# Depthwise convolution levels of a focal modulation layer, split by column parity instead of by channel pair

## The edit

Of the 64 rows of a banded matrix, 32 used to be a second channel; now they are the other column parity of the same channel. A partition is then channel half, column parity and row, and the free dimension has channel (32), image (4) and half column (16). A product takes two neighbouring columns to two neighbouring columns, so the levels need 3, 3 and 5 offsets instead of 3, 5 and 7, each with 64 columns (4 images, 16 half columns) instead of 128. The numbers of products are 1,408 and 960. Contexts, gates and queries are made already split by parity from operands with a stride of two, the context stays in PSUM and is transposed from there in four pieces, the queries come out as image pairs of one parity, and the residual input is rearranged by GpSimd and four DMAs between SBUF tiles. The sum of the lines for the global context is finished by TensorE instead of a transpose and a reduction on VectorE. Small buffers of the first layer now lie in the space of the bands, whose content is 11.5 MB instead of 7.7 MB. The core of the diff:

```diff
-CQ = C // W4
-LINE = BH * CQ * W
-
-
-PAD = KERNELS[-1] // 2
-WP = W + 2 * PAD
+CQ = C // 2
+U = W // 2
+N4 = NS * BH
+LINE = N4 * U
+
+
+REACH = tuple((kk // 2 + 1) // 2 for kk in KERNELS)
+PAD = max(REACH)
+WP = U + 2 * PAD
 PAIR = C
-LINED = NS * CQ * BH * WP
-
-
-
-BAND = tuple(C * kk for kk in KERNELS)
+LINED = CQ * N4 * WP
+
+
+
+BAND = tuple(C * (2 * reach + 1) for reach in REACH)
...
-STEPS = ((0, 0, 2), (1, 0, 2), (0, 2, 4), (1, 2, 4), (2, 0, 2), (3, 0, 2), (2, 2, 3), (3, 2, 3), (2, 3, 4), (3, 3, 4))
+STEPS = ((0, 0, 4), (1, 0, 4), (0, 4, 8), (1, 4, 8), (2, 0, 4), (3, 0, 4), (2, 4, 6), (3, 4, 6), (2, 6, 8), (3, 6, 8))
...
-        LINEV = BANDS[:, LINED_AT:LINED_AT + LINED].rearrange("p (s m w) -> p s m w", s=NS, w=WP)
+        LINEV = BANDS[:, LINED_AT:LINED_AT + LINED].rearrange("p (c n u) -> p c n u", n=N4, u=WP)
...
+            sp.wait_ge(sem("xb_ready"), NS)
+            for g in range(BH):
+                for t in range(2):
+                    images = XBP.rearrange("p (s g) n -> p s g n", g=BH)[C * t:C * (t + 1), :, g, :]
+                    sp.dma_start(images, XB2[C * g:C * (g + 1), :, t, :]).then_inc(sem("xbp_loaded"), 16)
...
-                    nc.scalar.activation(CTXC(s)[:, HALF * (n % 2):HALF * (n % 2 + 1)], ps[:, n, :], ACT.Identity,
-                                         bias=BC[:, CXB:CXB + 1]).then_inc(sem("ctx_out"), 1)
+                    nc.scalar.activation(ps[:, n, :], ps[:, n, :], ACT.Identity, bias=BC[:, CXB:CXB + 1]
+                                         ).then_inc(sem("ctx_out"), 1)
 
             def queries(s):
-                for n in (2 * s, 2 * s + 1):
-                    act.wait_ge(sem("q_mm"), n + 1)
-                    nc.scalar.activation(QT(s)[:, HALF * (n % 2):HALF * (n % 2 + 1)], ps[:, 6 + n % 2, :],
-                                         ACT.Identity, bias=BC[:, QB:QB + 1]).then_inc(sem("q_out"), 1)
+                act.wait_ge(sem("q_mm"), s + 1)
+                nc.scalar.activation(QT(s), unit(3), ACT.Identity, bias=BC[:, QB:QB + 1]).then_inc(sem("q_out"), 1)
...
-                dve.wait_ge(sem("ctx_out"), 2 * s + 2)
-                nc.vector.transpose(LINEV[:, s].rearrange("p m w -> p w m")[:, PAD:PAD + W, :],
-                                    CTXC(s).rearrange("p (h w) -> p w h", h=H)).then_inc(sem("lin_ready"), 1)
+            for n in range(N4):
+                dve.wait_ge(sem("ctx_out"), n + 1)
+                nc.vector.transpose(LINEV[:, :, n, PAD:PAD + U].rearrange("p c u -> p u c"), by_column(ps[:, n, :])
+                                    ).then_inc(sem("lin_ready"), 1)
             dve.wait_ge(sem("grow_ready"), 1)
-
-            grow = GROW.rearrange("p (h w) -> p w h", h=H)
-            link(nc.vector.transpose(GATES.rearrange("p (m w) -> p w m", w=W), grow))
-
-            def gated(l, channels, to, slots=range(NS)):
-
-                for s in slots:
-                    v = lined(CT2, channels)[:, s] if l == 2 else inner(channels)[:, s].rearrange(
-                        "p (c g) w -> p c g w", g=BH)
-                    ins = TT(lined(to, channels)[:, s], v, spread_gates(l, s, channels), ALU.mult)
+            link(nc.vector.transpose(GATES.rearrange("p (m u) -> p u m", u=U), by_column(GROW)))
...
+                return TT(lined(to, channels)[:, :, images], v[:, :, images], spread_gates(l, channels, images), ALU.mult)
+
+            def gated_across(channels, to):
+                v, f = inner(channels), spread_gates(1, channels)
+                for r in range(2):
+                    here, there = slice(PAIR * r, PAIR * (r + 1)), slice(PAIR * (1 - r), PAIR * (2 - r))
+                    ins = TT(lined(to, channels)[there], v[here], f[here], ALU.mult)
...
+                return nc.vector.tensor_reduce(LS[:, N4 * channels.start:N4 * channels.stop].rearrange("p (c n) -> p c n", n=N4),
+                                               lined(CT2, channels), AX.X, ALU.add)
...
-                for n, g in halves(s):
-                    mm(ps[:, n, :], WT[:, WCTX, :], g).then_inc(sem("ctx_mm"), 1)
+                for g in range(BH):
+                    image = slice(C * g, C * (g + 1))
+                    for a in range(W4):
+                        at = C * g + CQ * (a // 2)
+                        last = mm(ps[quarter[a], BH * s + g, :], WT[image, WCTX, at:at + CQ], parity(G4(s), a % 2)[image])
+                    last.then_inc(sem("ctx_mm"), 1)
...
+                for a in range(W4):
+                    last = mm(ps[quarter[a], 4, :], WT[:, WGA + s, H * a:H * (a + 1)], parity(G4(s), a % 2), s == 0, s == 1)
...
+                    for t in range(2):
+                        last = mm(ps[C * t:C * (t + 1), 6 + g, :], WT[image, WQ, image], parity(G4(s), t)[image])
+                last.then_inc(sem("q_mm"), 1)
...
             def conv(l, i, lo, hi, banks):
-                kk = KERNELS[l]
+                reach = REACH[l]
                 for c in range(lo, hi):
-                    for t in range(kk):
-                        at = PAD - kk // 2 + t
+                    for d in range(-reach, reach + 1):
                         for r in range(2):
                             rows = slice(PAIR * r, PAIR * (r + 1))
                             for odd in range(2):
-                                ch = 4 * (2 * i + odd) + c
-                                band = bands_of(l, range(ch, ch + 1))[rows, C * t:C * (t + 1)]
-                                v = LINEV[rows, :, BH * ch:BH * (ch + 1), at:at + W]
+                                ch = 8 * (2 * i + odd) + c
+                                at = BAND_AT[l] + ch * BAND[l] + C * (d + reach)
                                 to = 1 - r if odd else r
-                                o = ps[PAIR * to:PAIR * (to + 1), banks + odd, :].rearrange(
-                                    "p (s c g w) -> p s c g w", s=NS, c=4, g=BH)[:, :, c]
-                                last = mm(o, band, v, t == 0, t == kk - 1)
+                                o = ps[PAIR * to:PAIR * (to + 1), banks + odd, LINE * c:LINE * (c + 1)].rearrange(
+                                    "p (n u) -> p n u", u=U)
+                                last = mm(o, BANDS[rows, at:at + C], LINEV[rows, ch, :, PAD + d:PAD + d + U],
+                                          d == -reach, d == reach)
                 last.then_inc(sem(f"conv_mm{l}"), 1)
...
+                    for r in range(2):
+                        rows = slice(PAIR * r, PAIR * (r + 1))
+                        lines = LS[rows, :].rearrange("p (c n) -> p c n", n=N4)[:, :, BH * s + g]
+                        last = mm(ps[quarter[2 * g + r], 0, s:s + 1], lines, ones[rows, 0:1])
+            last.then_inc(sem("gsum_mm"), 1)
```

More of the change, by code:

```diff
@@ L134, in build, with early @@
         DIAG, SHIFT = GWH, GMASK
[L135 to L138, removed]
+        used = [0]
+        def early(n):
+            used[0] += n
+            return BANDS[:, used[0] - n:used[0]]
+        P1 = early(WB * 2 * H).rearrange("p (k m) -> p k m", k=WB)
+        P3 = early(WB * 2 * H).rearrange("p (k m) -> p k m", k=WB)
+        XOWN = early(CHUNK)
+        PAIRS = early(4 * P).rearrange("p (r n) -> p r n", r=2)
+        R64 = early(4 * P).rearrange("p (r n) -> p r n", r=2)
+        RBT = early(4 * P).rearrange("p (r n) -> p r n", r=2)
+        CTB = early(4 * P).rearrange("p (r n) -> p r n", r=2)
+        SUMA = early(2 * WB * 32).rearrange("p (r n) -> p r n", r=2)
+        CTC = early(2 * P)
+        VAR0, LNV, MSQ0 = early(P), early(P), early(P)
+        MEAN0 = early(2 * P).rearrange("p (r n) -> p r n", r=2)
+        BATCH1 = early(XCH * C + 1)
         ones = sb("ones", [P, P])
@@ L230, in build, with parity, chunk, by_column @@
         XO = [places(6)[:, HALF * i:HALF * (i + 1)] for i in range(4)]
[L231 to L236, removed]
+        CSQ = [places(1)[:, HALF * i:HALF * (i + 1)] for i in range(4)]
+        RS = [XBS[:, i // 2, HALF * (i % 2):HALF * (i % 2 + 1)] for i in range(4)]
+        def parity(v, t):
+            return v.rearrange("p (n t) -> p n t", t=2)[:, :, t]
+        def chunk(v, n):
+            return v[:, HALF * n:HALF * (n + 1)]
+        def by_column(v):
+            return v.rearrange("p (h u) -> p u h", u=U)
         def two_banks(n):
             return ps[:, 2 * (n % 2):2 * (n % 2) + 2, 0:HALF // 2]
-        def square(v):
-            return v.rearrange("p (h w) -> p h w", h=H)
         OT = [places(0)[:, HALF * i:HALF * (i + 1)] for i in range(4)]
@@ L249, in bands_of, with channels_of, spread_gates @@
             return BANDS[:, at:at + len(channels) * BAND[l]]
-        LINEV = BANDS[:, LINED_AT:LINED_AT + LINED].rearrange("p (s m w) -> p s m w", s=NS, w=WP)
+        LINEV = BANDS[:, LINED_AT:LINED_AT + LINED].rearrange("p (c n u) -> p c n u", n=N4, u=WP)
         def inner(channels):
[L255 to L261, removed]
-        def lined(v, channels):
[L264 to L271, removed]
+            return LINEV[:, channels, :, PAD:PAD + U]
```

(131 more changed lines are left out.)

77 lines of the change are left out of this document (32 added, 45 removed).

## What the kernel has to compute

```python
y = jnp.einsum('bhwc,cd->bhwd', x, Wf) + bf
q = y[..., :C]
ctx = y[..., C:2 * C]
gates = y[..., 2 * C:]
ctx_all = jnp.zeros_like(ctx)
for l, k in enumerate((k0, k1, k2)):          # 3x3, 5x5 and 7x7, one filter per channel
    ctx = gelu(dwconv_same(ctx, k))
    ctx_all = ctx_all + ctx * gates[..., l:l + 1]
ctx_global = gelu(jnp.mean(ctx, axis=(1, 2), keepdims=True))
ctx_all = ctx_all + ctx_global * gates[..., FOCAL_LEVEL:]
modulator = jnp.einsum('bhwc,cd->bhwd', ctx_all, Wh) + bh
x_out = q * modulator
mu = jnp.mean(x_out, axis=-1, keepdims=True)
var = jnp.mean(jnp.square(x_out - mu), axis=-1, keepdims=True)
x_out = (x_out - mu) * jax.lax.rsqrt(var + LN_EPS) * gamma + beta
x_out = jnp.einsum('bhwc,cd->bhwd', x_out, Wp) + bp
```

## Baseline

| what | value |
| --- | --- |
| median of three runs | 217.35 us |
| span of the profiled execution | 216.6 us (slowest of 8 cores, 213.0 to 216.6), beside the times above |
| TensorE busy | 188.4 us, 87%, 3,046 products |
| TensorE weight loads busy | 117.5 us, 54% |
| VectorE busy | 143.3 us, 66% |
| ScalarE busy | 113.1 us, 52% |
| GpSimd busy | 28.8 us, 13% |
| granted TensorE clock of that core | 1.00 |
| HBM read | 19.93 MB |

### Profiler output for the unedited kernel

How to read it: one execution, slowest core, us unless ns; L and a number is a source line. 1 busy time by engine, 2 the same in 40 slices (tenths; PEclk the granted TensorE clock), 3 DMA queues, 4 the chain that set the end, 5 groups by cost and what they waited for, 6 DMA issues and landing times.

```text
span 216.6 us, 7357 instructions; the slowest of 8 cores (213.0 to 216.6 us)
## 1 busy us (share of the span) xinstructions
PE 188.4 (87%) x3046; PEld 117.5 (54%) x3046; DVE 143.3 (66%) x260; ACT 113.1 (52%) x162; POOL 28.8 (13%) x30
## 2 busy tenths in 40 slices
PE   5697789987897899799989896979999999998991
PEld 5465355654575688524545332435437999884330
DVE  2239889999898664657206797964367558877743
ACT  2134677988776761597544773403654323124462
POOL 4000033113311200110000001011055000001042
PEclk9999999999999999999999999999999999999999
DMA  4997255099400000000000899940000000000013
GB/s 70 337 285 286 117 198 177 27 316 268 169 3 5 0 3 0 0 2 3 6 3 3 268 310 316 367 196 3 0 2 3 3 6 3 5 5 3 0 48 148
DMA packets 3633, 21.46 MB, mean 99 GB/s; under 512 B 528, under 2 KB 784, under 8 KB 2064
## 3 DMA queue, kind: packets, MB, share of 16 engines
q1 hardware_dynamic: 3600, 20.98, 29.5%
HBM read 19.93 MB, written 1.05 MB: 97 GB/s over the span
## 4 chain that ended last, share of the span: by engine, by line
PE 54%; DVE 15%; issue 13%; ACT 11%; DMA 4%; POOL 1%; DVEq 1%; ACTq 0%; SPq 0%; POOLq 0%
PE ps L1034 54%; ACT WORK L482 5%; DMA WORK<-xall 4%; ACT WORK L389 3%; DVE WORK L801 2%; DVE sums L853 1%; DVE PAIRS L631 1%; DVE CSUM L683 1%; DVE R L939 1%; DVE LS L955 1%; POOL gm L353 1%; DVE XBS L844 1%; DVE WORK L649 1%; ACT R L415 1%; DVE WORK L755 1%
## 5 line engine op out<-in xcount | busy, mean ns | idle before, releaser
L1034 PE MATMUL ps<-WORK,WT 64*64 64x512 f32 (+1 forms) x256 | 43.7, 606 | 6.0 <-ACT WORK L482 4.0
L482 ACT ACTIVATE WORK<-ps,BC 128x1024 f32<-128x1024 f32 x24 | 26.1, 1113 | 18.1 <-PE ps L1034 18.0
L1034 PE MATMUL ps<-BANDS 64*64 64x128 f32 x960 | 27.8, 270 | 0.5 <-issue 0.5
L1034 PEld LDWEIGHTS ps<-BANDS 64*64 64x64 f32 x960 | 26.7, 132 | 2.1 <-issue 2.1
L1034 PEld LDWEIGHTS ps<-WORK,WT 64*64 64x64 f32 (+1 forms) x256 | 12.9, 139 | 26.1 <-issue 25.8
L649 DVE TENSOR_TENSOR WORK<-WORK,R 128x2048 f32<-128x2048 f32 x8 | 18.3, 2289 | 2.2 <-ACT R L405 2.1
L683 DVE TENSOR_REDUCE CSUM<-WORK 128x32 f32<-128x2048 f32 x8 | 18.2, 2276 | 0.0
L1034 PE MATMUL ps<-WORK,SHARE 128*32 128x256 f32 x256 | 15.9, 382 | 2.3 <-DMA WORK<-xall 1.9
L1034 PE MATMUL ps<-WORK,P 64*64 64x256 f32 x256 | 15.7, 382 | 1.9 <-ACT R L415 1.9
L415 ACT ACTIVATE R<-ps 128x2048 f32<-128x2048 f32 x7 | 13.1, 1878 | 4.8 <-PE ps L1034 4.5
L389 ACT ACTIVATE WORK<-WORK 128x1024 f32<-128x1024 f32 (+1 forms) x8 | 11.0, 1370 | 7.2 <-DMA WORK<-xall 7.2
(11 more groups left out here) (169 smaller groups left out, 280.4 us busy)
## 6 DMA issues: line engine op xcount, KB each, us to landing
WORK<-xall SPq DMA_DIRECT2D x7, 1024.0 KB, 6.9
BANDS<-band SPq DMA_DIRECT2D x1, 3584.0 KB, 26.0
BANDS<-band SPq DMA_DIRECT2D x1, 2560.0 KB, 16.9
BANDS<-band SPq DMA_DIRECT2D x1, 1536.0 KB, 8.2
WT<-wmats SPq DMA_DIRECT2D x1, 1344.0 KB, 13.5
WORK<-xall SPq DMA_DIRECT2D x2, 512.0 KB, 7.4
XOWN<-xown SPq DMA_DIRECT2D x1, 1024.0 KB, 12.6
out<-WORK SPq DMA_DIRECT2D x4, 256.0 KB, 2.5
```

The costliest lines, as they stand in the source:

```text
L482: nc.scalar.activation(dst, unit(unit_of(job, s)), ACT.Silu, bias=BC[:, bias:bias + 1]).then_inc(out_of(job, s)[0], 1)
L1034: return nc.tensor.matmul(o, lhsT, rhs, start=start, stop=stop)
```

## A guess before measuring

From 159.4 us to the end of the depthwise stage the chain of waits was taken as almost wholly TensorE. 217.35 - 1.7 (products) - 0.5 (lead-in) - 0.5 (end) = 214.65 us, predicted as 214.7, range 209.5 to 222 us.

## On the chip

Run time went up by 4.4%.

The kernel after the change takes 226.66 us (median of four runs, 225.97 to 227.37); the kernel before, on the same chip, took 217.36 us. The ratio is 1.044, with a 95% interval of 1.040 to 1.048: the change makes the kernel 9.3 us slower. The profiled execution took 225.98 us, of which the slowest core's span is 224.4 us.

What follows compares the result with a forecast made beforehand.

Steps and rivals of the forecast that it cites:

- the price of a short product: Depthwise stage: 1,408 products at 18 to 19 ns each take 25.3 to 26.8 us against 27.8, gaining 1.7 us.
- The way to the other side: Depthwise stage: 64x64 weight loads pace products at 29 ns, 40.8 us, ending near 229 us; slower by over 1%: 0.26.
- The lead-in: Before the depthwise products: four transposes of about 1.13 us replace two of 2.03 us, gaining 0.5 us.
- The end: End of the kernel: fewer gating operations and undivided operands may give 0.5 us more.
- The larger bands: Band loads: 11.5 MB for 7.7 MB, said to land long before they are used; no time counted.

## Looking back

### Why the prediction was wrong

I forecast 214.7 us, a gain of 2.7, and the kernel took 226.66 us, 9.3 us more than before and outside of the range of 209.5 to 222.

**The main cause** is that the change raises the number of recorded banded products from 960 to 1,408, and in this stage a product costs what its two instructions (a weight load and the product) cost to bring in, not what its 64 columns cost. TensorE gets its instructions in blocks of 16 KB, 256 instructions or 128 recorded products with their weight loads, and without other load a block comes mostly once in 3.3 to 4.0 us, 3.7 us in the median. After the change TensorE works a block off in 2.1 us and stands still until 1.2 to 1.6 us after the end of the next block's packet, mostly for 1.3 to 2.1 us, 16.1 us in all on the slowest core. The stage's median went from 27.4 to 39.1 us. Doubling the columns of every product after the change moved the time from 226.7 to 228.1 us only; halving them in the kernel before left it at its time (ratio 1.0003); going back to 960 products with all else of the change kept gave 216.0 us; and with one register move behind every fourth product the standstills came after 114 products instead of 128, once more 256 instructions.

**The step that failed** is the price of a short product. I put each of the 1,408 products at 18 to 19 ns, 25.3 to 26.8 us for the stage, and so had it gain 1.7 us; it took 39.1 us, 11.7 more than before. The price came from 512 products of 32x32 that were busy for 9.2 us, and 20 ns from 256 others. Those are true busy times, but not of a long row. The timeline of the kernel before shows how they stood:

```profile
100.07 1.12 PE L1034 MATMUL ps<-WORK 32*32 32x32 f32 x64
101.12 1.09 PE L1034 MATMUL ps<-WORK,WT 64*64 64x512 f32 x8
102.14 1.12 PE L1034 MATMUL ps<-WORK 32*32 32x32 f32 x64
103.20 1.09 PE L1034 MATMUL ps<-WORK,WT 64*64 64x512 f32 x8
```

They came 64 at a time, each time followed by eight long products of 512 columns. That is 144 instructions in 2.1 us, 256 in 3.7 us: the long products gave the stream its time, and but for one idle stretch of 0.5 us (ending at 109.99 us, put down to issue) no standstill showed. The banded stage has no long products. The price in a burst was even better than I said, 16.4 ns; the price in a long row is 28 ns (39.1 us over 1,408). On 1,408 products this is 12 to 14 us more than the forecast.

**The way to the other side** that I named, 29 ns a product or 229 us if a 64x64 weight load paced the old stage, has nearly the right price and the wrong reason. The same weight loads run at 16.4 ns a product within a burst, so they do not pace it. I read 29 ns as a cost of 128 columns because 0.9 ns a column fitted it; the old stage was at two limits at once, 3.77 us of columns for 128 products and mostly 3.3 to 4.0 us for their instructions, and the row does not tell them apart. With the columns doubled after the change a product takes 28.8 ns of the stage, with the columns halved before it 27.8. Two signs could be read beforehand: packets of 16 KB came about once in 4 us, and on the slowest core two idle stretches of 0.2 us stood 128 products apart in the old stage:

```profile
184.59 3.78 PE L1034 MATMUL ps<-BANDS 64*64 64x128 f32 x128 [0.23 <-issue]
188.59 4.43 PE L1034 MATMUL ps<-BANDS 64*64 64x128 f32 x144 [0.22 <-issue]
```

Neither proves a limit, as a kernel that works off 128 products in 3.77 us needs a packet at that pace anyway.

**The lead-in**, the work ahead of the banded products, was right in kind and too small: I said 0.5 us, from four shorter transposes in place of two long ones. The banded products begin 2.9 us earlier in the median. On core 0 the context and gate products of the first two images took 2.17 us where the old ones took 3.70, as those of 64x32 run side by side, so the statistics behind them came sooner; the second pair's stretch with the queries took 3.23 us for 5.39; a transpose takes 1.05 us, not 1.13. About 0.7 us of the difference on that core was there ahead of the changed products and is not explained.

**The end**, for which I counted 0.5 us by fewer gating operations and undivided operands, gave nothing: 23.9 us before and 24.0 after from the last banded product on.

**The larger bands** (11.5 MB instead of 7.7) did no harm, as said: from 159 us to the end of the banded products TensorE waited for instructions (16.1 us) and the first transposes (0.9 us), and for no load.

### What to carry to other kernels

A long row of short products with a weight load each was bounded by its instructions here: count them, and if the work of 256 instructions is under some 3.7 us, expect that fewer columns save next to nothing and that every added product costs 26 to 31 ns. A price for a short product has to come from an equally long row of them, and where busy time fits one limit, look once at the instruction queue's packets for a second one. A cut made to test a stage should be spread over it, or the engine behind it becomes the new bottleneck, as VectorE did by 7.6 us here.

### What the runs showed of the hardware

The instruction stream as a limit was new to me, with its numbers: packets of 16 KB that take about 1.3 us, one mostly in 3.3 to 4.0 us, TensorE going on 1.2 to 1.6 us after a packet's end, standstills of mostly 1.3 to 2.1 us, at 128 recorded products and at 114 where moves were mixed in. The Trainium skill, "Advanced Engine Details and Errata", section "ISA Cache", gives 256 instructions for a line of 16 KB and speaks of only two lines; the 256 agree with the traces, and the number of lines no run here shows.

A semaphore wait whose value has long been reached costs some 100 ns between short products of TensorE: two recorded products and a wait took 136 ns, two products alone 33, and the pace was the same at a granted clock of 1.00 and of 0.50. A register move behind every fourth product costs about 60 ns: 28 of them made a burst 1.5 us longer, though 14 products fewer (0.2 us) stood in it.

The granted clock fell in the middle of the stage. In windows of the kernel after (us; busy and count of TensorE, its weight loads, VectorE, ScalarE, GpSimd; clock; DMA):

```profile
179.30:183.30 4.00, 2.12 (x131) 1.98 (x132) 2.63 (x5) 1.10 (x2) 0.00 (x0) 1.00 0.02 4
183.30:187.30 4.00, 2.09 (x132) 1.95 (x132) 2.37 (x4) 0.00 (x0) 0.00 (x0) 1.00 0.02 4
187.30:191.00 3.70, 3.04 (x132) 2.85 (x132) 2.26 (x6) 0.66 (x2) 0.00 (x0) 0.60 0.02 4
191.00:194.60 3.60, 2.28 (x129) 2.13 (x130) 1.67 (x5) 0.66 (x2) 0.00 (x0) 0.94 0.03 7
```

Since the start of the stage TensorE had been busy for little more than half of the time. Then the clock of one stretch was 0.60, so for most of it at the lower level of 1.2 GHz, and the same burst took 3.04 us for 2.1. It cost nothing: the standstill behind it was 0.7 us for 1.9, and the next burst began 3.7 us after this one, no later than elsewhere.
